# Attention with scores made twice: once by query row for the maxima, once transposed for the exponential

## The edit

The attention phase is written anew. The scores of a group of four heads are made by matmuls of 32 rows, each head in its own row tile of the array, so nothing is stacked by DMA: first by query row with a bf16 mask matmul on top ("S"), from which DVE takes the negated maxima; the maxima, split in two halves, are turned ("turn"); then the scores are made again with keys on the partitions ("T"), with a fourth pass that adds the negated maxima, and ACT's exponential over two heads at a time gives the probabilities already turned. POOL zeroes the corners on the diagonal, the values are multiplied in ("pv"), and the denominators come from DVE and POOL sums of the probabilities of two key blocks and matmuls with ones. S, T and some other steps share three pairs of banks; everything else that is short-lived shares one bank ("misc"). The halves of queries and keys have three buffers. The loop over batches is unrolled, and all steps of all batches are sorted by a position in one timeline, so that a batch's routing stands between the steps of the next. The halves of Wv and Wo go to HBM once and are loaded by turns into one buffer. The experts and the final norm are the same.

```diff
+            put(x - 9.0, "k", u)
+            put(x - 5.0, "q", u)
+        for i in range(3):
+            put(x + 4.0 * i, "S", u, i)
+            put(y + 2.0 + 4.0 * i, "T", u, i)
+            put(y + 6.4 + 4.0 * i, "pv", u, i)
+        put(x + 9.4, "max", u)
+        put(x + 10.8, "turn", u)
+        put(y + 10.6, "sum", u, 0)
+        put(y + 14.6, "sum", u, 1)
+        put(y + 14.7, "out", u)
+        put(y + 17.0, "denom", u)
+        if a == 0:
+            put(y + 17.1, "norm", u)
+            put(max(y + 17.5, slot_start(unit(b, 0, NC_ - 1)) + 1.0 + 0.1 * g), "oT", u)
+        else:
+            put(x + 11.0, "tail", u)
+            put(y + 18.6, "back", u)
+            put(y + 18.8, "divide", u)
+    return [step for _, _, step in sorted(at)]
+
+
...
+PAIR_USES = [use for s in STEPS for use in
+             ([s + (0,), s + (1,)] if s[0] in "ST" else [s + (0,)] if s[0] in ("projA", "back") else [])]
+PAIR = {use: n for n, use in enumerate(PAIR_USES)}
+PAIRS = 3
+
+Q_BLOCKS = (((3, 0, S),), ((2, 0, S - P), (0, S - P, P)), ((1, 0, 2 * P),))
+K_BLOCKS = (((0, 0, S),), ((1, 0, S - P), (3, S - P, P)), ((2, 0, 2 * P),))
+MASKED_COLS = ((S - P, S), (S - 2 * P, S), (P, 2 * P))
...
-        s_bank = [ctx.enter_context(nc.psum_tensor(f"s_bank{i}", [P, 512], F32)) for i in range(4)]
-        ring = [ctx.enter_context(nc.psum_tensor(f"ring{i}", [P, 512], F32)) for i in range(RING)]
+        pair = [ctx.enter_context(nc.psum_tensor(f"pair{i}", [P, 2, 512], F32)) for i in range(PAIRS)]
         o_bank = ctx.enter_context(nc.psum_tensor("o_bank", [P, S], F32))
+        misc = ctx.enter_context(nc.psum_tensor("misc", [P, 512], F32))
...
+                elif kind == "T":
+
+                    dst = probs[i][n % 2]
+                    for h in range(2):
+                        pool.wait_ge(exped, n * 6 + i * 2 + h + 1)
+                        for at in ((0, S - P) if i == 1 else (0,)):
+                            corner = dst[:, heads(h), at:at + P]
+                            last = pool.affine_select(out=corner, in_=corner, compare_op=ALU.is_ge, fill=0.0,
+                                                      base=0, pattern=[[0, 2], [1, P]], channel_multiplier=-1)
+                        last.then_inc(masked, 1)
+                elif kind == "sum" and i == 1:
+
+                    pool.wait_ge(pv_done, 3 * n + 3)
+                    pool.tensor_tensor(p2[:, :, P:2 * P], p2[:, :, P:2 * P], p13[n % 2][:, :, S - P:S], ALU.add).then_inc(summed_pool, 1)
...
-                    pe.wait_ge(exped, b * (2 * HEADS) + (a * HEADS + n - 3 + PRIME))
-                    cols = P * (qi + 1)
-                    nc.tensor.matmul(s_bank[n % 4][:, 0:cols], stack["q", buf][:, j, qi * P:(qi + 1) * P],
-                                     stack["k", buf][:, j, 0:cols], start=True, stop=True).then_inc(scored, 1)
...
+                elif kind == "S":
+                    if i == 0:
+                        pe.wait_ge(part_lo, max(KQ["k", n, 0], KQ["q", n, 0]) + 1)
+                    both = [take_pair("S", n, i, h) for h in range(2)]
+                    banks = [both[j // 2][:, j % 2, :] for j in range(HG)]
+                    for qi, at, width in Q_BLOCKS[i]:
+                        for q_half, k_half in (("hi", "hi"), ("hi", "lo"), ("lo", "hi")):
+                            for j in range(HG):
+                                rows = slice(j * DH, (j + 1) * DH)
+                                nc.tensor.matmul(banks[j][:, at:at + width], part["q", q_half, n % 3][rows, qi * P:(qi + 1) * P],
+                                                 part["k", k_half, n % 3][rows, 0:width],
+                                                 start=(at == 0 and q_half == k_half), stop=False,
+                                                 skip_group_check=True, tile_position=(j * DH, 0))
+                    lo, hi = MASKED_COLS[i]
+                    above = mask_bf[:, :] if hi - lo == P else mask_bf[:, :].unsqueeze(1).to_broadcast([P, 2, P])
+                    for j in range(HG):
+                        dst = banks[j][:, lo:hi]
+                        last = nc.tensor.matmul(dst if hi - lo == P else dst.rearrange("p (r n) -> p r n", n=P), ident_bf[:, :], above,
+                                                start=False, stop=True, skip_group_check=True)
+                        if j % 2 == 1:
+                            last.then_inc(s_filled, 1)
+                elif kind == "turn":
+                    bank = take_misc(step)
+                    pe.wait_ge(m_ready, n + 1)
+                    transposed(bank, [max_cols[:, qi, :] for qi in range(NT)]).then_inc(misc_filled, 1)
+                elif kind == "T":
+                    if i == 0:
+                        if n == 0:
+                            pe.wait_ge(pick_ready, 1)
+                        pe.wait_ge(max_copied, n + 1)
+                    both = [take_pair("T", n, i, h) for h in range(2)]
+                    banks = [both[j // 2][:, j % 2, :] for j in range(HG)]
+                    for kb, at, width in K_BLOCKS[i]:
+                        for p in range(4):
+                            for j in range(HG):
+                                rows = slice(j * DH, (j + 1) * DH)
+                                cols = slice(kb * P, (kb + 1) * P)
+                                left_op = pick[rows, :] if p == 3 else part["k", ("hi", "hi", "lo")[p], n % 3][rows, cols]
+                                right_op = (maxT[n % 2] if p == 3 else part["q", ("hi", "lo", "hi")[p], n % 3])[rows, S - width:S]
+                                last = nc.tensor.matmul(banks[j][:, at:at + width], left_op, right_op, start=(at == 0 and p == 0), stop=(p == 3),
+                                                        skip_group_check=True, tile_position=(j * DH, 0))
+                                if p == 3 and j % 2 == 1 and kb == K_BLOCKS[i][-1][0]:
+                                    last.then_inc(t_filled, 1)
+                elif kind == "pv":
+                    b, a, g = split(n)
+                    if i == 0:
+                        if n:
+                            pe.wait_ge(out_copied, n)
+                        if a == 0:
+                            pe.wait_ge(v_ready, (b + 1) * NT)
+                        else:
+                            pe.wait_ge(ctx_loaded, 16 * (b + 1))
+                    pe.wait_ge(masked, n * 6 + i * 2 + 2)
+                    v = ctxv if a else vals
+                    for kb, at, width in K_BLOCKS[i]:
                         for j in range(HG):
-                            h = g * HG + j
-                            last = nc.tensor.matmul(o_bank[j * DH:(j + 1) * DH, qi * P:(qi + 1) * P], v[:, kb, h * DH:(h + 1) * DH],
-                                                    probsT[(n * HG + j) % TURNED][:, kb * P:(kb + 1) * P],
-                                                    start=(kb == 0), stop=(kb == qi), tile_position=(0, j * DH))
+                            head = g * HG + j
+                            last = nc.tensor.matmul(o_bank[j * DH:(j + 1) * DH, S - width:S], v[:, kb, head * DH:(head + 1) * DH],
+                                                    probs[i][n % 2][:, j, at:at + width], start=(i == 0), stop=(i == 2),
+                                                    skip_group_check=True, tile_position=(0, j * DH))
                     last.then_inc(pv_done, 1)
-                elif kind == "outT":
-                    pe.wait_ge(o_copied, b * (2 * NC_) + (a * NC_ + n + 1 + PRIME))
-                    transposed(b, step, [outT[:, t * P:(t + 1) * P] for t in range(NT)])
-                elif kind == "oT":
-                    pe.wait_ge(o_normed, b * NC_ + (n + 1))
-                    transposed(b, step, [o_sb[:, t, n * P:(n + 1) * P] for t in range(NT)])
+                elif kind == "denom":
+                    bank = take_misc(step)
+                    pe.wait_ge(summed_dve, n + 1)
+                    pe.wait_ge(summed_pool, n + 1)
+                    for src, lo in ((p0[n % 2], 0), (p2, 2 * P)):
+                        for j in range(HG):
+                            last = nc.tensor.matmul(bank[j * DH:(j + 1) * DH, lo:S], ones[:, 0:DH], src[:, j, :], start=(lo == 0), stop=(lo != 0),
+                                                    skip_group_check=True, tile_position=(0, j * DH))
+                    last.then_inc(misc_filled, 1)
+                elif kind == "back":
...
-                    act.activation(probs[n % PROBS][:, 0:cols], s_bank[n % 4][:, 0:cols], ACT.Exp,
-                                   bias=neg_max[g % 2][:, qi, j:j + 1], scale=-1.0,
-                                   accum_out=denom[g % 2][:, qi, j:j + 1]).then_inc(exped, 1)
-                elif kind == "probsT" and n % 2 == 1:
-                    wait_filled(act, b, step)
-                    if a or n >= TURNED:
-                        act.wait_ge(pv_done, b * (2 * UNITS) + (a * UNITS + (n - TURNED) // HG + 1))
```

(89 more changed lines are left out.)

1032 lines of the change are left out of this document (536 added, 496 removed).

## What the kernel has to compute

```python
def _mhsa(X, ln_g, ln_b, Wq, bq, Wk, bk, Wv, bv, Wo, bo):
    ...
    scores = jnp.einsum('bhqd,bhkd->bhqk', Q, K) / jnp.sqrt(jnp.float32(D_HEAD))
    scores = jnp.where(causal, scores, jnp.float32(-jnp.inf))
    A = jax.nn.softmax(scores, axis=-1)
    AV = jnp.einsum('bhqk,bhkd->bhqd', A, V)
    ...
    return AV @ Wo + bo

def _mha(q, k, v):                      # k and v are the context
    scores = jnp.einsum('bhqd,bhkd->bhqk', qh, kh) / math.sqrt(hd)
    scores = jnp.where(causal[None, None], scores, jnp.asarray(MASKED_BIAS, scores.dtype))
    attn = jax.nn.softmax(scores, axis=-1)
    out = jnp.einsum('bhqk,bhkd->bhqd', attn, vh)

x = _layernorm(x + _L0_attn_ref(x, ...), axis=-1)
x = _layernorm(x + _L0_xattn_ref(x, ctx_2048, ctx_2048), axis=-1)
x = _layernorm(x + _L0_ffn_ref(x, ...), axis=-1)
```

## Where the time went without the edit

| | before |
|---|---|
| median of three executions | 1675.07 us (1670.85 to 1679.79) |
| the profiled execution: its own time, and its span | 1686.17 us, 1684.6 us |
| PE busy | 1280.7 us (76%), 9288 matmuls |
| DVE busy | 1009.1 us (60%) |
| ACT busy | 900.6 us (53%) |
| POOL busy | 702.0 us (42%) |
| DVE mask and maximum (two groups, line 932) | 137.6 and 123.8 us, and 72.3 us to read the maxima out |
| ACT exponential (line 823) | 268.0 us, and 101.2 us to read the sums out |
| turned probabilities copied by DVE and by ACT | 124.7 and 111.2 us |

### Its profile

The page is one execution under the profiler, slowest core; times in us unless marked ns, Lnnn a source line. Parts: engine busy times, 40 slices in busy tenths (PEclk is TensorE's granted clock), DMA queues, the critical chain, the costliest instruction groups (busy, mean ns, idle before and its releaser), DMA issues. The chain is left out here.

```text
span 1684.6 us, 30684 instructions
## 1 busy us (share of the span) xinstructions
PE 1280.7 (76%) x9288; PEld 1035.1 (61%) x9288; DVE 1009.1 (60%) x2404; ACT 900.6 (53%) x2070; POOL 702.0 (42%) x698
## 2 busy tenths in 40 slices
PE   5777787778777787777777761099999999999960
PEld 4565556555456565456665541098888888888850
DVE  4364576364676364675564762077777777777746
ACT  3363563463563463563562650077777777777740
POOL 2010321720321720321721323656767767777644
PEclk9799779798879788899899875599999999999985
DMA  7230413230413230413331211379999999999968
GB/s 228 64 96 16 120 39 103 67 98 11 117 42 106 63 94 16 116 42 109 82 85 32 74 28 53 102 215 273 275 280 281 281 278 277 274 274 284 278 129 299
DMA packets 117306, 240.07 MB, mean 143 GB/s; under 512 B 27152, under 2 KB 33040, under 8 KB 117136
## 3 DMA queue, kind: packets, MB, share of 16 engines
q1 hardware_dynamic: 79568, 156.63, 30.6%
q0 software_dynamic: 37568, 81.36, 20.4%
HBM read 134.95 MB, written 52.63 MB: 111 GB/s over the span
## 5 line engine op out<-in xcount | busy, mean ns | idle before, releaser
L823 ACT ACTIVATE probs<-s_bank,neg_max 128x384 f32<-128x384 f32 (+3 forms) x512 | 268.0, 526 | 173.5 <-DVE neg_max L932 166.7
L640 PE MATMUL ring<-ident,probs 128*128 128x128 f32 x1280 | 272.1, 322 | 113.9 <-ACT probs L823 112.0
L1141 POOL DMA_INDIRECT residual_sum<-y,slots x128 | 240.4, 1878 | 126.6 <-ACT y L1254 107.1
L640 PEld LDWEIGHTS ring<-ident,probs 128*128 128x128 f32 x1280 | 171.4, 159 | 175.3 <-issue 85.2
L691 PE MATMUL s_bank<-stack_k,stack_q 96*128 96x384 f32 (+3 forms) x512 | 227.9, 463 | 27.5 <-DMA stack_q<-part_q_lo 11.3
L1168 PE MATMUL ps_gu<-exT_hi,gu_hi 128*128 128x256 f32 x768 | 223.5, 291 | 0.0
L1168 PE MATMUL ps_gu<-exT_hi,gu_lo 128*128 128x256 f32 x768 | 218.2, 284 | 0.0
L1168 PE MATMUL ps_gu<-exT_lo,gu_hi 128*128 128x256 f32 x768 | 218.1, 284 | 0.0
L1282 DVE TENSOR_TENSOR gu_lo<-gu,gu_hi 128x1536 fp32r<-128x1536 f32 x64 | 112.5, 1758 | 173.8 <-ACT gu_hi L1217 173.8
L932 DVE CUSTOM_DVE_ANT_0 s_bank<-s_bank,mask,least 128x128 f32<-128x128 f32 (+3 forms) x256 | 137.6, 555 | 75.3 <-PE s_bank L691 73.0
L932 DVE CUSTOM_DVE_ANT_0 s_bank<-s_bank,mask 128x128 f32<-128x128 f32 (+3 forms) x256 | 123.8, 503 | 65.4 <-PE s_bank L691 53.4
(11 more groups left out here) (176 smaller groups left out, 2657.3 us busy)
## 6 DMA issues: line engine op xcount, KB each, us to landing
gu<-in_gate_up SPq DMA_DIRECT2D x64, 768.0 KB, 8.3
stack_q<-part_q_hi SPq DMA_DIRECT2D x256, 64.0 KB, 2.4
dn<-in_down SPq DMA_DIRECT2D x64, 256.0 KB, 4.1
stack_k<-part_k_hi SPq DMA_DIRECT2D x192, 64.0 KB
stack_k<-part_k_lo SPq DMA_DIRECT2D x128, 64.0 KB
dn<-in_down SPq DMA_DIRECT2D x64, 128.0 KB, 5.5
stack_q<-part_q_lo POOLq DMA_DIRECT2D x80, 64.0 KB, 2.3
xin<-in_x SPq DMA_DIRECT2D x4, 1024.0 KB, 5.6
```

Of the source, the lines that this page charges most:

```text
L640: last = nc.tensor.transpose(bank[:, P * i:P * (i + 1)], src, ident[:, :])
L823: act.activation(probs[n % PROBS][:, 0:cols], s_bank[n % 4][:, 0:cols], ACT.Exp, bias=neg_max[g % 2][:, qi, j:j + 1], scale=-1.0, accum_ou ...
L1141: pool.indirect_dma_start(acc[e % 2], bass.IndirectOffsetOnAxis(ap=slots[:, e, t:t + 1], axis=0), y[e % 2][:, t, :], None, compute_op=ALU. ...
```

## A guess before measuring

PE was taken as the bound in attention, about 139 us a batch, 160 us at 85% occupancy: 45 + 4 x 160 + 75 = 760, with 594 for the other phases 1354, leaned to 1340 us, range 1235 to 1440.

## On the chip

The edit hardly moved the run time (+0.46%).

The change left the time where it was, a little on the slow side: 1688.85 us against 1679.96 us (medians of eleven executions each; the 1675.07 us above is that of three), a ratio of 1.0046 (95% interval 1.0025 to 1.0068), where 1340 us had been forecast. The profiled execution took 1688.13 us (span 1686.4 us).

The account below looks back on a forecast made before the run.

Parts of the forecast that it names:

- the sum of 1354 us: Whole kernel: attention 45 + 4 x 160 + 75 of tail = 760 us, with 594 us for expert and final phases.
- 45 and 75 us: Attention phase: a head of 45 us ahead of the first batch and a tail of 75 us after the four batches.
- The leaning from 1354 to 1340 us: Whole kernel: the forecast was set a little lower, at 1340 us, as routing was to hide behind the next batch.
- 122 forecast: DVE in attention: about 15 us per group of four heads with low halves, sums and normalization, so 122 us a batch.
- 139 us: PE in attention: about 139 us of work a batch, projections included, if row tiles overlap; this was to be the bound.
- 85% occupancy: PE in attention: 85% occupancy, since in-order queues share three pairs of banks, so a batch takes some 160 us.
- The rival: Attention scores: row tiles do not overlap, 13.7 us more per group, about 1720 us in all; slower was given 0.04.
- 4.6 us if four row tiles overlap: PE's scores per group of four heads: 35,840 columns, 18.3 us one head after another, 4.6 us with four tiles overlapping.
- 32 matmuls ended in 1.08 us: PE matmuls in column tiles: a profile row was taken to show that they overlap, 32 matmuls in 1.08 us.
- Routing hides behind the next batch: Attention phase: a batch's routing was to be hidden by the next batch's work, the reason for forecasting 1340 us.

## Looking back

### Why the prediction was wrong

**A batch was to take 160 us and takes up to 245.6 us.** The four batches take 209, 246, 246 and about 221 us, 921 us where 4 x 160 = 640 us had been forecast: 281 of the 335 us by which the sum of 1354 us missed. Most of the rest lies ahead of the first batch and behind the last, where 45 and 75 us had been put. The leaning from 1354 to 1340 us added 14 us. The expert phase (601 us, and 603 before) and DVE's work (128 us a batch, 122 forecast) were as predicted. In the second batch PE is busy 184 us where 139 us had been counted, and idle 61 us where 85% occupancy allowed 21 us.

**The main cause is the waiting, not the miscounted work.** With only the high halves multiplied, PE's work in a batch fell to 145 us, near the 139 us counted, and a batch still took 221 us, with PE idle for 76 us: 61 of the 86 us over the forecast remained. The kernel took 1591.6 us, some 250 us more than forecast. The step that failed most is therefore the occupancy of 85%; the steps below that counted PE's work come second.

**What was removed freed less than it showed.** Turning the probabilities had 67.5 us of PE in a batch, but PE's busy time fell by 11 us only, from 195.5 to 184.2 us. Scores with their masks rose from 56.0 to 65.3 us and the denominators came with 14.1 us. Most of the rest is overlap: in the kernel before, the lines of PE's matmuls add up to 237 us in a batch in which PE was busy 195.5 us, so that a line taken out shortens the busy time by less than its own. PE's idle time stayed (57 us in a batch before, 61 us after).

**The rival was not it.** The strongest way to the other side was that the four row tiles don't overlap. They do: 384 matmuls of the scores by row, 122,880 columns, take 23.9 us in a batch, 0.195 ns a column, where the projections in the same batch take 0.528 ns (192 matmuls of 512 columns in 51.9 us). That is 2.7 times, and 3.0 times for the transposed scores (163,840 columns in 29.3 us), with the granted clock not the same for all; in one unit of cross-attention at a granted clock of 1.00 it is 0.162 ns for the transposed scores (20,480 columns in 3.31 us) against 0.491 ns (12,288 in 6.03 us), 3.0 times. The Trainium skill ("TensorE: Matmul & The Clock Gate", Part 3, Measured speedup vs the span model) gives 3.07 for four row tiles; the trace comes close to it. The rival's time, about 1720 us, lies near the measured one by luck: it was worked out from 250 us of PE work in a batch, and there were 184.

**The step "4.6 us if four row tiles overlap" was mis-sized.** It priced the scores of a unit (a group of four heads in one of the two attentions, eight to a batch) at one head after another, 18.3 us, and divided by four. A unit's scores cost 6.65 us on average over a batch (53.2 us for eight), and masks 1.5 us more: 65.3 us a batch.

**The step "32 matmuls ended in 1.08 us" was misread.** It took 32 records of value matmuls for 32 matmuls. A float32 matmul leaves two records in the trace here: the 128 value matmuls of a batch are 256 records, and the 320 of the kernel before are 640. So a float32 matmul of 128 columns cost twice what was taken: at a granted clock of 1.00 a unit's values took 2.78 us for 40 blocks of 128 columns, 70 ns each and not 34. Values and denominators measure 24.8 + 14.1 = 38.9 us a batch; at 34 ns for each of their 512 blocks they would be 17 us.

**The step "85% occupancy" failed most.** It was a guess, not a row: the kernel before kept PE busy for 77% of a batch, the kernel after for 75%. Each engine works through one list of steps in order, and the long steps of one stage stood ahead of short steps of another. Three causes were changed alone, each in a run of its own set against the kernel with the change: spreading the 32 slot stores on POOL, which stood between maskings, 34 us; a quarter of the maxima's columns on DVE, 47 us; multiplying only the high halves, which took 153 us out of PE's busy time, 97 us. All three together gave 198 us. "Routing hides behind the next batch", the reason for leaning lower, did not hold: its stores stood in POOL's queue ahead of sums that PE needed, and a batch beside routing took 246 us, the first one, without it, 209 us. With the stores left out a batch still took 229 us; what else makes the difference was not taken apart.

**The interval between self- and cross-attention was left out of the sum.** It lasts 75 us, some 50 us more than a unit, as the cross scores need the norm of all heads. It isn't a cost that goes with the dependency: with the queries taken from the context the kernel took 1692.4 us, no less. Its steps stayed in the same queues: with PE's work, maxima and stores relieved, and no dependency, PE waited 10.5 us for 0.5 us of DVE work behind 12 us of sums, moments and norm; cutting this chain in pieces behind the maxima took 1514.4 us to 1475.2 us, 39 us or about four times the wait. That queueing is shown; it is not the whole of the interval, since with the dependency kept the same kernel took 1490.9 us. How the rest divides between PE's projection work and waits stays open.

**Less work was partly given back as waiting and clock.** With one pass instead of three for the maxima alone the kernel took 1694.0 us: in a unit of cross-attention at a granted clock of 1.00 PE did 1.3 us less and the unit was 0.45 us shorter, and the mean granted clock of the whole kernel fell to 0.868 from 0.886; the one execution with 0.879 took 1671.7 us. With the low halves left out everywhere the clock fell to 0.832.

**What would have been right.** From rows of the kernel before: two records for a float32 matmul (640 records of value matmuls in a batch for 320 in the program), no factor of four from a row that no trace shows, and the occupancy of PE that it had, 195.5 of 252.8 us or 77%. One batch of the kernel before:

```profile
331.98:584.76 252.78, 195.49 (x1460) 143.97 (x1459) 143.51 (x442) 124.63 (x374) 74.77 (x101) 0.85 0.27 73
```

The columns are the window, its length, busy us of PE, PE's weight loads, DVE, ACT and POOL with their instructions, and the granted clock; DMA follows. With that occupancy alone and the 139 us as counted a batch takes 180 us and the sum is about 1430 us; with the 184 us that were measured a batch takes 238 us, and the sum, 1666 us, is no change.

### What to carry to other kernels

When a rebuilt stage takes work from one engine and leaves several at 50 to 75%, sum each in-order queue by what stands ahead of the step that another engine waits for, not by shares: two microseconds of masking behind five stores of 1.28 us cost PE 7 us. Take the occupancy from the kernel at hand, 77% here, and not from hope. Where steps are placed by a list of positions, bursts and long chains should be cut in pieces and put behind the short steps that others wait for. Spreading the burst of stores and moving POOL's bias additions, with cheaper maxima, took the rebuilt kernel from 1689 to 1593 us, 5.4% under the kernel before; cutting a long chain gave 39 us in a version without the low halves and the dependency, and was not run in the full kernel.

### What the runs showed of the hardware

A DVE product of two operands in SBUF took 5.62 us where POOL added four rows of tensors at the same time, and 0.69 us in the next unit, without them. Timelines of the kernel after, DVE, POOL, and DVE in the next unit:

```profile
602.50 5.62 DVE L959 TENSOR_TENSOR xn<-outT,scale_rows 128x512 f32<-128x512 f32 x1
...
602.64 4.92 POOL L517 TENSOR_TENSOR x<-x,bo_rows 128x512 f32<-128x512 f32 x4
...
632.38 0.69 DVE L959 TENSOR_TENSOR xn<-outT,scale_rows 128x512 f32<-128x512 f32 x1
```

The Trainium skill ("SBUF — State Buffer", Summary: rules for kernel authors) says that when DVE has two SBUF inputs while GpSimd reads SBUF, the second to issue blocks until the first is done. The rows agree in part: here DVE, which started 0.14 us earlier by the trace, ended only after all four additions of POOL and not after one. With the additions moved to another place (with other changes: the kernel of 1594.39 us) all 16 of these products took 0.69 us.

Four row tiles of 32 rows, with widths of 128 to 512 columns, ran 2.7 to 3.0 times as fast per column as the full-height projections of the same batch: 0.195 and 0.179 ns a column against 0.528 ns, at a mean granted clock of 0.87 over the batch.
